# Causal attention on one core: the mask moves from TensorE products to GpSimd and VectorE, and the sums to the end of each key block

## The diff under test

The mask products leave TensorE. For the scores, GpSimd sets the future entries of `probs` to zero after ScalarE has written them (`cut_future`), and the sums of these slots wait for that. For the maxima, VectorE adds the mask in the instruction that takes the maximum; its constant becomes 512 columns wide. A slot has four positions, with one head's scores at each; `ps_top`, and in every second slot `ps_bottom`, come after all four.

```diff
-POSITIONS = 6
-SCORE_AT = {0: 0, 1: 1, 3: 2, 4: 3}
-TOP_AT, BOTTOM_AT = 2, 5
-TILE_AT, TURN_AT = (0, 1, 3, 4), 3
+POSITIONS = HG
+TILE_AT, TURN_AT = (0, 1, 2, 3), 2
...
+            def cut_future(i, ls, j):
+
+                c = ls % TC
+                w0 = P * (j - RT * c)
+                corner = probs[:, probs_buffer(ls, j), :, w0:w0 + P]
+                pool.wait_ge(probs_ready, HG * (slot_no(i, ls, j) + 1))
+                nc.gpsimd.nop(nofuse=True)
+                pool.affine_select(out=corner, in_=corner, compare_op=ALU.is_ge, fill=0.0, base=0,
+                                   pattern=[[0, HG], [1, P]], channel_multiplier=-1).then_inc(cut_ready, 1)
...
                     for k in range(STEP_SLOTS[ls] // 2):
+                        for j in (2 * k, 2 * k + 1):
+                            if j >= RT * c and (c, j) != (0, 2):
+                                cut_future(i, ls, j)
                         add_pair(i, ls, k)
                         if k == 0:
...
+                            if c == 0:
+                                cut_future(i, ls, 2)
                             if has_before:
                                 divide(*before)
...
-                nc.vector.tensor_reduce(maxima[:, u.step % TC, h, tb, sc + 1:sc + 2], ps_side[:, u.bank, 0:width],
-                                        AX.X, ALU.max).then_inc(side_read, 1)
+                found, tested = maxima[:, u.step % TC, h, tb, sc + 1:sc + 2], ps_side[:, u.bank, 0:width]
+                if masked:
+                    nc.vector.nop(nofuse=True)
+                    nc.vector.tensor_tensor_reduce(tested, tested, mask_qk[:, CH - width:CH], 1.0, FAR, ALU.add, ALU.max,
+                                                   found).then_inc(side_read, 1)
+                else:
+                    nc.vector.tensor_reduce(found, tested, AX.X, ALU.max).then_inc(side_read, 1)
...
-                if masked:
-                    last = nc.tensor.matmul(ps_scores[:, bank, w0:w0 + P], ident_b[:, :], mask_kq[:, :],
-                                            start=False, stop=True)
...
-                if masked:
-                    last = nc.tensor.matmul(ps_side[:, u.bank, width - P:width], ident_b[:, :], mask_qk[:, :],
-                                            start=False, stop=True)
...
-                pe.wait_ge(probs_ready, HG * (J + 1))
+                if j >= RT * c:
+                    pe.wait_ge(cut_ready, cuts_no(i, ls, j) + 1)
+                else:
+                    pe.wait_ge(probs_ready, HG * (J + 1))
...
-                            if at == TOP_AT:
-                                tops(i, ls, j)
-                            if at == BOTTOM_AT and j >= 3 and j % 2 == 1:
-                                bottoms(i, ls, j // 2 - 1)
...
                             for u in uses(i, ls, j, at):
                                 use_side(i, u)
+                        tops(i, ls, j)
+                        if j >= 3 and j % 2 == 1:
+                            bottoms(i, ls, j // 2 - 1)
```

More of the change, by code:

```diff
@@ L307, in _ @@
             peeled(pe, pair, N)
-POSITIONS = 6
-SCORE_AT = {0: 0, 1: 1, 3: 2, 4: 3}
-TOP_AT, BOTTOM_AT = 2, 5
-TILE_AT, TURN_AT = (0, 1, 3, 4), 3
-READ_BOTTOM, TURN_BOTTOM, INVERT_BOTTOM, SPREAD_INVERSE = (2, 0), (2, 1), (2, 3), (2, 4)
+POSITIONS = HG
+TILE_AT, TURN_AT = (0, 1, 2, 3), 2
+READ_BOTTOM, TURN_BOTTOM, INVERT_BOTTOM, SPREAD_INVERSE = (2, 0), (2, 1), (2, 2), (2, 3)
 SIDE_BANKS = SCORE_BANKS = 3
@@ L472, in pair_no, with cuts_no @@
         return BODY_SLOTS // 2 * i + SLOTS_BEFORE[ls] // 2 + k
+    def cuts_no(i, ls, j):
+        return RT * step_no(i, ls) + j - RT * (ls % TC)
     def kind(i):
@@ L550, in attend @@
         later = sb("later", [P, P])
-        ident_b = sb("ident_b", [P, P], BF16)
-        mask_qk = sb("mask_qk", [P, P], BF16)
-        mask_kq = sb("mask_kq", [P, P], BF16)
+        mask_qk = sb("mask_qk", [P, CH], BF16)
         ps_scores = pb("ps_scores", [P, SCORE_BANKS, CH])
@@ L562, in attend @@
         v_loaded = [sem(f"v_loaded{p}") for p in range(2)]
-        scores_ready, probs_ready = sem("scores_ready"), sem("probs_ready")
+        scores_ready, probs_ready, cut_ready = sem("scores_ready"), sem("probs_ready"), sem("cut_ready")
         tops_done, pair_summed, bottoms_done = sem("tops_done"), sem("pair_summed"), sem("bottoms_done")
@@ L658, in _ @@
             step(pool.memset(mask_qk[:, :], 0.0))
-            step(pool.affine_select(out=mask_qk[:, :], in_=mask_qk[:, :], compare_op=ALU.is_ge, fill=FAR,
+            last_keys = mask_qk[:, CH - P:CH]
+            step(pool.affine_select(out=last_keys, in_=last_keys, compare_op=ALU.is_ge, fill=FAR,
                                     base=0, pattern=[[-1, P]], channel_multiplier=1))
@@ L664, in _ @@
                                     base=0, pattern=[[-1, P]], channel_multiplier=1))
-            step(pool.tensor_copy(ident_b[:, :], ident[:, :]))
             step(pool.memset(maxima[:, :, :, :, :], 0.0))
@@ L673, in _ @@
             step(pool.memset(k_stack[QK_ROWS:STACK, 0, :, :].bitcast(F32), 1.0))
-            step(pool.memset(mask_kq[:, :], 0.0))
-            step(pool.affine_select(out=mask_kq[:, :], in_=mask_kq[:, :], compare_op=ALU.is_ge, fill=FAR,
-                                    base=0, pattern=[[1, P]], channel_multiplier=-1))
             picked = later
@@ L721, in add_pair @@
                     pool.wait_ge(tops_done, slot_no(i, ls, j))
-                pool.wait_ge(probs_ready, HG * (slot_no(i, ls, j) + 1))
+                if j >= RT * c:
+                    pool.wait_ge(cut_ready, cuts_no(i, ls, j) + 1)
+                else:
+                    pool.wait_ge(probs_ready, HG * (slot_no(i, ls, j) + 1))
                 pool.tensor_tensor(probs[:, one, :, w0:CH], probs[:, one, :, w0:CH], probs[:, other, :, w0:CH],
@@ L769, in take_max @@
             def take_max(i, u):
-                h, tb, sc, width, _ = tile(u)
+                h, tb, sc, width, masked = tile(u)
                 dve.wait_ge(side_ready, use_no(i, u) + 1)
-                nc.vector.tensor_reduce(maxima[:, u.step % TC, h, tb, sc + 1:sc + 2], ps_side[:, u.bank, 0:width],
-                                        AX.X, ALU.max).then_inc(side_read, 1)
+                found, tested = maxima[:, u.step % TC, h, tb, sc + 1:sc + 2], ps_side[:, u.bank, 0:width]
[5 more added lines that the diff above has]
+                    nc.vector.tensor_reduce(found, tested, AX.X, ALU.max).then_inc(side_read, 1)
             def negate(i, u):
@@ L920, in body @@
                         for at in range(POSITIONS):
-                            if at in SCORE_AT and not ends(i, ls, j):
-                                exps(*next_slot(i, ls, j), SCORE_AT[at])
+                            if at < HG and not ends(i, ls, j):
+                                exps(*next_slot(i, ls, j), at)
                             for u in uses(i, ls, j, at):
@@ L942, in take_scores @@
                 w0 = max(0, P * (j - RT * c))
-                masked = j >= RT * c
                 if j == 0 and h == 0:
@@ L950, in take_scores @@
                 last = nc.tensor.matmul(ps_scores[:, bank, w0:CH], k_stack[0:STACK, par, h, j * P:(j + 1) * P],
-                                        q_stack[0:STACK, c, h, w0:CH], start=True, stop=not masked)
-                if masked:
-                    last = nc.tensor.matmul(ps_scores[:, bank, w0:w0 + P], ident_b[:, :], mask_kq[:, :],
-                                            start=False, stop=True)
+                                        q_stack[0:STACK, c, h, w0:CH], start=True, stop=True)
                 last.then_inc(scores_ready, 1)
@@ L966, in max_tile @@
                 c, par = u.step % TC, u.step // TC % 2
-                h, tb, sc, width, masked = tile(u)
+                h, tb, sc, width, _ = tile(u)
                 if u.tile == 0:
@@ L970, in max_tile @@
                 last = nc.tensor.matmul(ps_side[:, u.bank, 0:width], q_stack[0:QK_ROWS, c, h, tb * P:(tb + 1) * P],
-                                        k_stack[0:QK_ROWS, par, h, sc * CH:sc * CH + width], start=True, stop=not masked)
-                if masked:
-                    last = nc.tensor.matmul(ps_side[:, u.bank, width - P:width], ident_b[:, :], mask_qk[:, :],
-                                            start=False, stop=True)
+                                        k_stack[0:QK_ROWS, par, h, sc * CH:sc * CH + width], start=True, stop=True)
                 last.then_inc(side_ready, 1)
@@ L1044, in body @@
                         for at in range(POSITIONS):
-                            if at in SCORE_AT and not ends(i, ls, j):
-                                take_scores(*next_slot(i, ls, j), SCORE_AT[at])
-                            if at == TOP_AT:
-                                tops(i, ls, j)
-                            if at == BOTTOM_AT and j >= 3 and j % 2 == 1:
-                                bottoms(i, ls, j // 2 - 1)
```

(9 more changed lines are left out.)

## The computation

```python
scores = jnp.einsum('bthd,bshd->bhts', q, k)
mask = jnp.tril(jnp.ones((T, T), dtype=scores.dtype))
scores = scores * mask
attn = jax.nn.softmax(scores / T ** 0.5, axis=-1)
out = jnp.einsum('bhts,bshd->bthd', attn, v).reshape(B, T, H * Dh)
```

## The kernel as it stood

| | before |
|---|---|
| time, median of 3 (lowest to highest) | 3654.21 us (3653.01 to 3654.22) |
| the profiled execution: its time, its span | 3651.95 us, 3650.2 us |
| busy between 600 and 3100 us: PE, DVE, ACT, POOL | 2463.94, 1657.94, 1342.17, 1520.75 us |
| granted TensorE clock in that stretch | 0.99 of full speed |
| mask products L973 and L953 | 1,024 of 234 ns and 1,024 of 232 ns |
| maxima L773, a tile of 512 columns | 684 ns |
| pair sums on GpSimd L723, widest form | 192 of 4,579 ns |

### Profiler output for the unedited kernel

The page is one execution under the profiler, slowest core; times in us unless marked ns, Lnnn a source line. Parts: engine busy times, 40 slices in busy tenths (PEclk is TensorE's granted clock), DMA queues, the critical chain, the costliest instruction groups (busy, mean ns, idle before and its releaser), DMA issues. The chain is left out here.

```text
span 3650.2 us, 65236 instructions
## 1 busy us (share of the span) xinstructions
PE 3490.8 (96%) x20716; PEld 2047.6 (56%) x20716; DVE 2223.3 (61%) x4028; ACT 1674.9 (46%) x3281; POOL 1948.7 (53%) x1297
## 2 busy tenths in 40 slices
PE   7999997999999999999999999999999999479997
PEld 6888885445545445445545545554455453158886
DVE  4333334776767666666666766666676663248887
ACT  2222221455555555555555555554555555024443
POOL 0000003466565565656566665665655667049998
PEclk9999997999999999999999999999999999789999
DMA  4545545222313133131322312233131310534452
GB/s 179 190 172 187 184 171 154 54 50 70 77 35 80 42 83 83 31 83 43 83 59 55 77 49 66 54 76 77 31 82 43 82 36 13 180 130 170 176 192 90
DMA packets 213078, 345.61 MB, mean 95 GB/s; under 512 B 19828, under 2 KB 56692, under 8 KB 212264
## 3 DMA queue, kind: packets, MB, share of 16 engines
q1 hardware_dynamic: 212776, 341.76, 31.6%
HBM read 205.37 MB, written 134.23 MB: 93 GB/s over the span
## 5 line engine op out<-in xcount | busy, mean ns | idle before, releaser
L773 DVE TENSOR_REDUCE maxima<-ps_side 128x1 f32<-128x512 f32 (+3 forms) x2560 | 1444.6, 602 | 606.1 <-PE ps_side L970 459.2
L884 ACT ACTIVATE probs<-ps_scores 128x512 f32<-128x512 f32 (+3 forms) x2560 | 1281.3, 532 | 1152.9 <-PE ps_scores L950 628.6
L723 POOL TENSOR_TENSOR probs<-probs 128x2048 f32<-128x2048 f32 (+1 forms) x320 | 1182.6, 3696 | 775.2 <-ACT probs L884 775.2
L950 PE MATMUL ps_scores<-q_stack,k_stack 98*128 98x512 f32 (+3 forms) x2560 | 1064.5, 420 | 21.5 <-issue 16.3
L970 PE MATMUL ps_side<-k_stack,q_stack 96*128 96x512 f32 (+3 forms) x2560 | 1024.6, 405 | 22.7 <-DMA k_stack<-qk_scr 15.4
L950 PEld LDWEIGHTS ps_scores<-q_stack,k_stack 98*128 98x128 f32 x2560 | 490.3, 192 | 746.9 <-ACT probs L884 620.5
L1016 PE MATMUL ps_top<-probs,v_in 128*32 128x512 f32 (+3 forms) x5120 | 600.2, 541 | 4.6 <-DVE top L816 4.1
L970 PEld LDWEIGHTS ps_side<-k_stack,q_stack 96*128 96x128 f32 x2560 | 502.2, 197 | 96.5 <-DVE maxima L773 23.1
L1030 PE MATMUL ps_bottom<-probs,ones 128*32 128x512 f32 (+1 forms) x2560 | 314.2, 563 | 0.1
L147 POOL TENSOR_TENSOR var_eps<-moments,eps 128x4 f32<-128x4 f32 x16 | 3.2, 202 | 497.3 <-DVE moments L166 497.3
L973 PE MATMUL ps_side<-mask_qk,ident_b 128*128 128x128 bf16 x1024 | 239.9, 234 | 0.0
(11 more groups left out here) (166 smaller groups left out, 4053.3 us busy)
## 6 DMA issues: line engine op xcount, KB each, us to landing
qk_scr<-qk_out SPq DMA_DIRECT2D x128, 512.0 KB, 2.8
q_stack<-qk_scr SPq DMA_DIRECT2D x192, 256.0 KB, 4.1
k_stack<-qk_scr SPq DMA_DIRECT2D x192, 256.0 KB, 6.1
x_in<-in_L_attn_x SPq DMA_DIRECT2D x32, 1024.0 KB, 10.0
att_scr<-att_out SPq DMA_DIRECT2D x64, 512.0 KB, 3.1
attT<-att_scr SPq DMA_DIRECT2D x32, 1024.0 KB, 7.9
v_scr<-v_out SPq DMA_DIRECT2D x64, 256.0 KB, 2.0
v_in<-v_scr SPq DMA_DIRECT2D x16, 1024.0 KB, 10.1
```

Source lines behind the costliest of these rows:

```text
L723: pool.tensor_tensor(probs[:, one, :, w0:CH], probs[:, one, :, w0:CH], probs[:, other, :, w0:CH], ALU.add).then_inc(pair_summed, 1)
L773: nc.vector.tensor_reduce(maxima[:, u.step % TC, h, tb, sc + 1:sc + 2], ps_side[:, u.bank, 0:width], AX.X, ALU.max).then_inc(side_read, 1)
L884: nc.scalar.activation(probs[:, probs_buffer(ls, j), h, w0:CH], ps_scores[:, score_bank(ls, j, h), w0:CH], ACT.Exp, scale=SCALE).then_inc( ...
L950: last = nc.tensor.matmul(ps_scores[:, bank, w0:CH], k_stack[0:STACK, par, h, j * P:(j + 1) * P], q_stack[0:STACK, c, h, w0:CH], start=Tru ...
```

## A guess before measuring

TensorE was taken to bound the attention. Mask products (164 us) and paired sums (64 us) save about 230 us, less 40 us for waits: 3,464 us predicted, range 3,400 to 3,545, chance of faster 0.89.

## Timing with the edit

New time over old: 0.9702, so faster.

| | before | after |
|---|---|---|
| time, median | 3654.22 us (3653.01 to 3654.35) | 3544.93 us (3541.61 to 3548.27) |
| ratio, with its 95% interval | | 0.9702 (0.9685 to 0.9718) |
| the profiled execution: its time, its span | 3651.95 us, 3650.2 us | 3541.61 us, 3539.6 us |
| TensorE instructions | 20,716 | 18,668 |
| last product of the attention ends about | 3098 us | 2987 us |

What follows compares the result with a forecast made beforehand.

Steps and rivals of the forecast that it cites:

- 40 for all waits: Allowance of 40 us for waits on cuts and on the score and tile banks, mostly in the short steps of four slots.
- about 230: TensorE's queue in the attention: 164 us from mask products and 64 us from paired sums, together about 230 us saved.
- TensorE bounds the attention: Between 600 and 3100 us TensorE is busy 2,464 of 2,500 us; removed work saves time unless a wait replaces it.
- The two sums side by side: TensorE's two sums placed together save one way in and out, about 0.2 us in 320 slots: 64 us.
- 2,048 mask products: TensorE's mask products: 0.12 us each by starts, mean taken as 0.08 us because some exposed weight load stays; 164 us.
- VectorE keeps its slack: VectorE's masked maximum reads two operands; the nearest such row takes 691 ns, about as long as the plain maximum's 684 ns.
- A cut takes 0.6 to 1.2 us: GpSimd: 256 cuts of 512 elements a partition, 0.6 to 1.2 us each, up to 300 us of its idle time.
- some 2 us of slack: GpSimd's cuts queue behind pair sums of up to 4.58 us; sums coming last in the slot leave this slack.
- The forecast of the slower side: Cuts queue behind pair sums; 256 diagonal slots each hold TensorE 1.1 us, 282 us in all: 3,706 us; slower, chance 0.08.

## Afterwards

### Why the prediction was right in direction and the gain was little over half of it

The main cause of the gain is TensorE's shorter queue, and the main cause of its being 109 us and not 190 is the cutting of future probabilities on GpSimd: with the cuts left out the kernel took 3450.55 us, with them 3544.93, so they cost 94 us where the prediction allowed 40 for all waits. The shorter queue was worth 203 us (3653.08 to 3450.55) where it had about 230. On its own, the part that moves the scores' mask to GpSimd loses: the mask products were worth 63 us, and the cuts that replace them cost 94.

In what follows a slot is one block of 128 keys, a step one chunk of 512 queries, a group four heads of one sequence, and a pair sum adds the exponentials of two slots on GpSimd.

- *TensorE bounds the attention, and what leaves its queue leaves the time.* Right. Built up part by part, the time fell from 3653.08 us to 3586.28 with the new order alone, to 3514.01 with VectorE's mask as well, and to 3450.55 without the scores' mask products.
- *The two sums side by side save about 64 us.* Right: 67 us measured for the order alone, although the start of the loop's passes grew from 16 to 32 us of waiting with it.
- *2,048 mask products are worth 0.08 us each, 164 us.* A little high: dropping 1,024 saved 72 us and the other 1,024 saved 63, together 136 us or 0.066 us each. The listed 234 ns of one would have given 479 us. The starts in the timeline were the right thing to read.
- *VectorE keeps its slack.* Right. The masked maximum took 697 ns and 139 ns more for reading the result, but TensorE waited for tiles' maxima for some 16 us in all with no cuts.
- *A cut takes 0.6 to 1.2 us, up to 300 us of GpSimd's idle time.* Right: 633 ns, 160 us busy in all.
- *The cuts stand in order behind pair sums of up to 4.58 us, but the sums come last in the slot, which leaves some 2 us of slack; 40 us for all waits.* This is the step that failed. The slack was there: at the worst place 3.4 us lie between the slot's last exponential and the moment when TensorE could use the cut. The queue ahead of the cut was mis-sized, and the 40 us were worked out from no place in it. By the prediction's own figures, 4.58 us of pair sum against 2 us of slack already left up to 2.6 us to stand. In the second step of a group six pieces follow each other with almost no rest, 1.29, 4.60, 1.30, 1.28, 4.57 and 1.26 us, and only then comes the cut; TensorE stands about 2.5 us, and does so in 15 of 16 groups, 37 us. The prediction looked mostly to the short steps of four slots, where the stands come to 18 us. With slot 12 of the fourth step all stands come to some 69 us. It is a matter of order and of load: cutting earlier, with the same work, took 38 us off, but left a stand of 1.76 us in the second step.
- *A wait costs what it lasts.* This was assumed without being said, and is wrong here. Behind a stand the granted clock fell to half, and the sum behind it took 1.79 us instead of 0.99. With the largest stand filled by products that change nothing, the wait stayed as long, the clock stayed full, and the kernel, on another chip, was 13 us faster by the medians and 20 by the ratios. Of the 94 us, some 69 are stands, which leaves about 25 for what follows them. By the filled stand, the clock behind the largest stand alone makes up more than half of that; how the rest divides is not shown.

The forecast of the slower side, a hold of 1.1 us in every one of 256 diagonal slots, had the right mechanism, but it struck 3 slots of the 16 that a group has, not all.

Not settled: why all engines together wait at the start of five passes of the loop, TensorE for 6.3 to 7.0 us, where it waited 2.7 to 3.9 us before. It comes with the order alone. No run cut future probabilities under the old order, so what the new order adds to or takes from the stands is not known.

### What to carry to other kernels

When work moves from the bounding engine to one with idle time, its mean share of busy time says little: write out the queue ahead of the new piece at the place where the bounding engine will need it, for every kind of step (here the worst was not the shortest), and add up the durations. Price a removed instruction by the distance of starts around it, not by its listed duration. And price a new stand of TensorE at more than its length, if the trace shows the granted clock falling behind it; here a good third more.

### What the runs showed of the hardware

At the stand in the second step, about 2.5 us longer than the step takes without a wait, the granted clock fell from full to half (1.2 GHz) in 14 of the 15 groups that have it. Even the stand at slot 2 of the first step, 1.41 us from start to start in place of 0.40, was followed by half clock in 5 of 15 groups. The Trainium skill says in "TensorE: Matmul & The Clock Gate" (What's actually happening) that "the default state is throttled, and activity releases the throttle"; the traces agree: ten products on zeros in the place of the largest stand kept the granted clock at 1.00 there.

A mask product of 128 columns cost TensorE 0.07 us on average, under a third of its listed duration of 0.23 us. At the place shown it held the queue for 0.04 us, while the weight load of the product behind it started with it and took 0.20 us; that product then took 0.32 us to the next start instead of 0.24.

As a masked maximum VectorE's add-and-maximum over 512 columns ran as two instructions, 697 and 139 ns, where the plain maximum took 681 ns. GpSimd's cut of 4 by 128 elements a partition took 633 ns, where one of 128 elements took 294 ns.
